# Loading attention vectors into one partition, and spreading them and the score rows with TensorE

**Trace summary.** One profiled execution on the slowest core, in us unless ns is written; L12 is line 12 of the kernel. 1 busy time (PEld: TensorE's weight loads), 2 busy tenths in 40 slices (PEclk: granted clock), 3 DMA queues, 4 the chain that ended last, 5 costly groups with the idle time before them and its releaser, 6 DMA issues.

```text
span 304.5 us, 6485 instructions; the slowest of 8 cores (298.0 to 304.5 us)
## 1 busy us (share of the span) xinstructions
PE 283.9 (93%) x2466; PEld 244.5 (80%) x2466; DVE 239.2 (79%) x521; ACT 216.7 (71%) x358; POOL 76.9 (25%) x113
## 2 busy tenths in 40 slices
PE   8599959999999999999999999997999999989886
PEld 6379939999999999999999998754666657667666
DVE  3488799999989899898998786763988889946442
ACT  3235489999888899888998864225769878599531
POOL 3023600232222202222112221130699200002020
PEclk9779997999999999999999999997999999999999
DMA  6999381662442353423440000005200000000001
GB/s 129 234 233 364 119 338 19 239 215 83 157 130 59 142 153 142 157 69 119 143 157 0 2 0 2 0 3 184 94 0 3 3 2 0 2 2 3 0 1 37
DMA packets 7791, 28.48 MB, mean 94 GB/s; under 512 B 1104, under 2 KB 3664, under 8 KB 5200
## 3 DMA queue, kind: packets, MB, share of 16 engines
q1 hardware_dynamic: 7760, 28.07, 28.9%
HBM read 27.80 MB, written 0.26 MB: 92 GB/s over the span
## 4 chain that ended last, share of the span: by engine, by line
PE 75%; DVE 9%; ACT 6%; issue 5%; DMA 3%; POOL 2%; SPq 0%; DVEq 0%; ACTq 0%
PE pa L499 26%; PE pt L413 10%; PE pq L413 9%; PE pq L584 6%; PE pq L436 6%; PE pa L599 5%; PE pt L531 4%; PE pt L542 3%; DMA att<-in_attn 3%; PE pa L713 2%; PE pq L693 2%; DVE ring L1132 2%; PE pa L565 1%; DVE edge_mask L1036 1%; ACT weight_a L813 1%
## 5 line engine op out<-in xcount | busy, mean ns | idle before, releaser
L499 PE MATMUL pa<-proj_a,weight_a 128*128 128x256 f32 x256 | 75.3, 294 | 0.7 <-DVE weight_b L1056 0.4
L499 PE MATMUL pa<-proj_b,weight_a 128*128 128x256 f32 x256 | 72.6, 284 | 0.0
L499 PE MATMUL pa<-proj_a,weight_b 128*128 128x256 f32 x256 | 72.6, 284 | 0.0
L499 PEld LDWEIGHTS pa<-proj_a,weight_a 128*128 128x128 f32 x256 | 49.3, 192 | 2.8 <-issue 2.7
L499 PEld LDWEIGHTS pa<-proj_b,weight_a 128*128 128x128 f32 x256 | 49.3, 193 | 0.0
L499 PEld LDWEIGHTS pa<-proj_a,weight_b 128*128 128x128 f32 x256 | 49.2, 192 | 0.0
L1056 DVE TENSOR_TENSOR weight_b<-pq,weight_a 128x1024 fp32r<-128x1024 f32 x32 | 39.2, 1224 | 6.6 <-ACT weight_a L813 6.3
L940 ACT ACTIVATE ring<-ring,least 128x1024 f32<-128x1024 f32 x32 | 36.9, 1155 | 6.0 <-DVE least L1132 6.0
L368 POOL TENSOR_TENSOR brstd<-own_var,minus_half 128x1 f32<-128x1 f32 x16 | 8.8, 550 | 121.7 <-DVE own_var L1087 121.7
L413 PE MATMUL pt<-ident,ring 128*128 128x128 f32 x256 | 35.8, 283 | 2.6 <-ACT ring L940 1.8
L413 PE MATMUL pq<-ident,edge 128*128 128x128 f32 x256 | 34.1, 278 | 3.5 <-ACT edge L834 3.2
(11 more groups left out here) (156 smaller groups left out, 526.1 us busy)
## 6 DMA issues: line engine op xcount, KB each, us to landing
adj_in<-in_adj SPq DMA_DIRECT2D x18, 1024.0 KB, 5.3
x_tile<-in_x SPq DMA_DIRECT2D x16, 128.0 KB, 3.7
w<-in_W SPq DMA_DIRECT2D x2, 1024.0 KB, 5.8
x_in_rows<-in_x SPq DMA_DIRECT2D x3, 512.0 KB, 11.0
x_in_rows<-in_x SPq DMA_DIRECT2D x2, 256.0 KB, 3.1
key_value<-in_Wkv SPq DMA_DIRECT2D x1, 512.0 KB, 11.6
last_rows<-in_late_rows SPq DMA_DIRECT2D x1, 512.0 KB, 4.7
w<-in_W SPq DMA_DIRECT2D x1, 256.0 KB, 5.4
```

What stands on the lines that cost most here:

```text
L499: last = pe.matmul(pa[:, t % 2, 0:D], weights[:, h, k * P:(k + 1) * P], rows[:, j, :], start=(j == 0 and i == 0), stop=(j == NT - 1 and i ...
```

**Old kernel.**

| | us |
|---|---|
| time, median of 3 runs | 305.11 (303.25 to 325.6) |
| the profiled execution | 306.32 |
| its span on the slowest core, core 6 | 304.5 |
| spans of cores 0 to 3 | 300.2, 303.1, 303.3, 298.1 |
| spans of cores 4, 5 and 7 | 301.1, 300.9, 298.0 |
| TensorE busy on core 6 | 283.9 (93%) |
| VectorE busy on core 6 | 239.2 (79%) |
| attention vectors, issue to landing, core 6 | 8.9 |

**Task.**

```python
h = relu(layernorm(x))                       # x: 2048 x 256
hW = h @ W                                   # 256 x 256
s1, s2 = hW @ attn[:256], hW @ attn[256:]    # attn: 512 x 1
e = leaky_relu(s1[:, None] + s2[None, :], 0.2)
p = softmax(where(adj > 0, e, -9e15), axis=1)        # 2048 x 2048
x = x + elu(p @ hW)
h = relu(layernorm(x))
# then one masked cross-attention layer: 8 heads, sources h, targets h_target,
# mask adj, followed by a 256-1024-256 GELU block
return x + layer(h, h_target, adj)
```

**Change tried.** The attention vectors are loaded as one row of 512 numbers into one partition (`att_row`), right after the first load of x. One matmul with a stationary row of -0.5 spreads them to 128 partitions of PSUM, and VectorE reads them there, with its factors multiplied by -2 to make up for it. Two of the nine first keep-warm products are taken out ahead of it. The rows of s2 are made by a transpose of the broadcast column, where a matmul with the identity made them.

```diff
@@ -104,7 +104,7 @@
         node_i, node = sb("node_i", [P, NT], I32), sb("node", [P, NT])
         targets, own_x = sb("targets", [P, TT, D]), sb("own_x", [P, TT, D])
         stats, mv, rstd = sb("stats", [P, NT, 6]), sb("mv", [P, NT, 2]), sb("rstd", [P, NT])
-        less_mean = sb("less_mean", [P, XG])
+        less_mean, att_row = sb("less_mean", [P, XG]), sb("att_row", [1, 2 * D])
         tstats, tmv, trstd = sb("tstats", [P, TT, 6]), sb("tmv", [P, TT, 2]), sb("trstd", [P, TT])
         least = sb("least", [P, 2 * QUAD, QUAD])
         recip = sb("recip", [P, TT, HEADS])
@@ -142,7 +142,7 @@
         edge = sb("edge", [P, SLOTS, N], scope=graph)
         a_only = ExitStack()
         w0 = sb("w0", [P, KC, AUG], scope=a_only)
-        att, junk = sb("att", [P, 2, D], scope=a_only), sb("junk", [P, D], scope=a_only)
+        junk = sb("junk", [P, D], scope=a_only)
         a_only.close()
         weight_a, weight_b = sb("weight_a", [P, PARTS, WIDE], F32R, graph), sb("weight_b", [P, PARTS, WIDE], F32R, graph)
         proj_a, proj_b = sb("proj_a", [P, NT, D], F32R, graph), sb("proj_b", [P, NT, D], F32R, graph)
...
@@ -280,9 +280,9 @@
                 sp.dma_start(x_in_rows[:, first:end, :], x[:, first:end, :]).then_inc(x_in[g], 16)
             load_group(0)
+            sp.dma_start(att_row[:], attn0.rearrange("n o -> o n")).then_inc(att_in, 16)
             load_group(1)
             sp.dma_start(w0[:, :, 0:D], W0).then_inc(w0_in, 16)
-            sp.dma_start(att[:].rearrange("p i d -> p (i d)"), attn0.rearrange("n o -> o n").broadcast_to([P, 2 * D])).then_inc(w0_in, 16)
             for g in range(2, len(X_GROUPS)):
                 load_group(g)
             sp.dma_start(target_rows[:], h_target).then_inc(target_in, 16)
@@ -413,6 +413,12 @@
                 return pe.transpose(dst, src, ident[:])
+            def spread_attention():
+
+                pe.wait_ge(att_in, 16)
+                pe.wait_ge(ones_made, 1)
+                pe.matmul(pa[:, 1, :], minus_half[0:1, 0:1].broadcast_to([1, P]), att_row[:], start=True, stop=True).then_inc(A_att, 1)
+
             def turn_pair(p):
                 for t in (2 * p, 2 * p + 1):
                     if t < XG:
@@ -442,7 +448,7 @@
                 after(pe, A_row, g - 1)
                 for k in range(XG):
                     t = g * XG + k
-                    last = pe.matmul(pa[:, g % 2, k * P:(k + 1) * P], s12[:, t, 1:2].broadcast_to([P, P]), ident[:], start=True, stop=True)
+                    last = turn(pa[:, g % 2, k * P:(k + 1) * P], s12[:, t, 1:2].broadcast_to([P, P]))
                 last.then_inc(A_spread, 1)
             def spread_lift():
@@ -605,7 +611,8 @@
                 turn_pair(2 * g)
                 turn_pair(2 * g + 1)
-            keep_warm(pa[:, 0, 0:D], 9)
+            keep_warm(pa[:, 0, 0:D], 7)
+            spread_attention()
             turn_pair(0)
             keep_warm(pa[:, 0, 0:D], 1)
             turn_pair(1)
@@ -1016,11 +1023,12 @@
             def attention_weights():
-                dve.wait_ge(w0_in, 32)
+                dve.wait_ge(w0_in, 16)
+                dve.wait_ge(A_att, 1)
                 for n in range(2 * KC):
                     c, i = divmod(n, 2)
                     after(dve, A_weights, n)
-                    dve.scalar_tensor_tensor(out=junk[:], in0=w0[:, c, 0:D], scalar=-1.0 if i else -ALPHA, in1=att[:, i, :], op0=ALU.mult, op1=ALU.mult,
+                    dve.scalar_tensor_tensor(out=junk[:], in0=w0[:, c, 0:D], scalar=2.0 if i else 2.0 * ALPHA, in1=pa[:, 1, i * D:(i + 1) * D], op0=ALU.mult, op1=ALU.mult,
                                              accum_out=w0[:, c, D + i:D + i + 1]).then_inc(A_weights, 1)
             def low_pair(p):
```

More of the change, by code:

```diff
@@ L181, in build @@
         x_loaded = [sem(f"x_loaded{i}") for i in range(X_SLOTS)]
-        w0_in, target_in, node_in, key_value_in, query_in, late_in, ffn_in, stored = sems(
-            "w0_in target_in node_in key_value_in query_in late_in ffn_in stored")
+        w0_in, att_in, target_in, node_in, key_value_in, query_in, late_in, ffn_in, stored = sems(
+            "w0_in att_in target_in node_in key_value_in query_in late_in ffn_in stored")
         ident_zeroed, ident_made, ones_made, node_made, bq_scaled, lift_made, own_masked, values_ready = sems(
             "ident_zeroed ident_made ones_made node_made bq_scaled lift_made own_masked values_ready")
-        A_weights, A_stats, A_aggr, A_var, A_root, A_shift, A_first_normed, A_normed, A_turned, A_hT, A_proj, A_high, A_low, A_scores, A_spread, A_row = sems(
-            "A_weights A_stats A_aggr A_var A_root A_shift A_first_normed A_normed A_turned A_hT A_proj A_high A_low A_scores A_spread A_row")
+        A_att, A_weights, A_stats, A_aggr, A_var, A_root, A_shift, A_first_normed, A_normed, A_turned, A_hT, A_proj, A_high, A_low, A_scores, A_spread, A_row = sems(
+            "A_att A_weights A_stats A_aggr A_var A_root A_shift A_first_normed A_normed A_turned A_hT A_proj A_high A_low A_scores A_spread A_row")
         B_mask, B_least, B_leaky, B_exp, B_T, B_a, B_b, B_av = sems("B_mask B_least B_leaky B_exp B_T B_a B_b B_av")
```

**Effect.** Change in run time: -1.1%.

The changed kernel took 301.9 us against 305.65 us of the kernel before (medians of 14 runs each); the ratio is 0.989, with a 95% interval of 0.9868 to 0.9911. The time lies in the predicted range; the gain is 3.4 us by the ratio and 3.75 us by the medians, where 5.6 us were predicted.

What follows compares the result with a forecast made beforehand. The wide 256 KB load was taken to bound the slowest core's first stage. Third pair at 14.7 us plus 282 to 284 us gives spans of 297 to 299 us, some 5.6 us shorter: 299.5 us predicted, range 296.5 to 303.5 us.

Steps and rivals of the forecast that it cites:

- the wide load bounds the first stage of the slow cores: First stage, slowest core: the load of 256 KB into 128 partitions sets when the third pair is projected, 20.77 us.
- the 5.20 us that VectorE waits for its data and the 3.64 us that TensorE does: Slowest core, first stage: VectorE idle 5.20 us for the attention vectors, then TensorE 3.64 us for the extra W0 columns.
- the lower clock is part of the price: Slowest core, first sixteen projections: TensorE returns from its idle time at the lower clock and takes 6.29 us.
- VectorE starts its products at 7.2 us, when W0 lands: Extra columns of W0: W0 issued at 1.64 us takes 5.4 us to land; products run from about 7.2 to 9.1 us.
- the sum: First stage: W0's issue and landing, VectorE's products to 9.1 us, then 5.6 us to the third pair at 14.7 us.
- the third pair comes at 14.7 us: Projection of the third pair of tiles: at 14.7 us, if its own load of x is there in time.
- its 5.6 us: Core 3's row of statistics and normalising before the third pair: 15.80 - 10.18 = 5.6 us, taken as unchanged.
- the rest keeps its length: From the third pair's start to the span's end: still 282 to 284 us, so the earlier start passes through.
- the transposes change nothing: Spread by transposes: the same shapes as before, so no change in time.
- The way to no gain that was feared: After the first projections: x lands late regardless, TensorE idles and drops to the lower clock; 305.5 us, no separate chance given.

**Why the gain came, and why it was smaller than forecast.**

**The main cause.** The kernel before loaded one row of 2 KB into 128 partitions, 256 KB in all, ahead of the x of tiles 4 to 15. From 6 to 9 us four of the eight cores moved under 100 GB/s with their DMA engines 0.85 to 1.06 busy, and the x behind the load came late: on core 1 at 13.20 us, and at 11.59 us in the changed kernel. VectorE works in program order, and on a core that waits for it the third pair of tiles (4 and 5) is projected 5.7 us after that x is there. On the slowest core TensorE was late as well and worked at the lower clock, which took 1.9 us more. With the wide load put back into the changed kernel, into a buffer that nobody reads, the time was 305.63 us, against 305.56 us of the kernel before measured beside it, and 301.9 us without it. Most of this seems to be the repeated row: with 256 KB of different rows in that place the ratio to the kernel before was 0.9921 (0.9887 to 0.9956), with the one row 1.0006 (0.9984 to 1.0027), and without either 0.989. The different rows came from another tensor, and that kernel ran on another chip beside the kernel before, so that the repetition alone makes the difference is likely and not shown. The transposes are the smaller part of the gain: 0.9 us of stage A on every core, and 1.0 us in the medians when they were made alone (304.52 against 305.56 us; the ratio's interval, 0.9953 to 1.0007, still holds no gain). From there to the changed kernel it is 304.52 - 301.9 = 2.6 us, and 305.63 - 301.9 = 3.7 us from the kernel with the unused load. These are two readings of what the load cost, 2.6 and 3.7 us, which the intervals do not part.

**That the wide load bounds the first stage of the slow cores:** right.

**That it does so by the 5.20 us that VectorE waits for its data and the 3.64 us that TensorE does:** this is the step that failed as a price. The waits were there, and on the slowest core, core 6, the chain did run through them: the third pair came 1.9 us later than the x alone would have let it. But the wait for the vectors ran beside a second one, for x: on core 1 of the kernel before the x came at 13.20 us, after the products for the columns were done. In the kernel with the unused wide load nobody waited for it, the sixteen first projections took 3.65 to 3.73 us on every core, and the time was that of the kernel before: without the wait and with the load nothing is gained. A view that names what ended each idle time is right about each single wait, and silent about the one that comes next.

**That the lower clock is part of the price:** right, but not tied to the vectors. Before the change the granted clock of the slowest core was 0.50 from 12 to 18 us, and its sixteen projections took 6.29 us, where 3.65 us is the full rate. With the unused wide load TensorE's gap lay behind those projections, 4.09 us of it in wait for x on core 0; the clock was 0.50 from 17 to 20 us, and from the third pair to the first transpose of stage B it took 22.59 us, where all cores of the changed kernel took 20.87 to 20.90 us. The load opens the gap in both: by the late vectors ahead of the projections, or by the late x behind them. In the changed kernel the longest wait of TensorE there was 2.20 us, and its clock stayed at 1.00 on all cores from 9 to 18 us.

**That VectorE starts its products at 7.2 us, when W0 lands:** too early by 0.5 to 1.8 us. They started at 7.73 to 9.03 us. On six of the eight cores the last to come was the matmul that spreads the vectors. TensorE came to it at 6.49 to 7.79 us, after seven keep-warm products, and its 512 columns took 1.12 us. W0, issued at 1.94 to 2.04 us and landed 4.9 to 6.0 us later, was about where the sum had it; the sum left out TensorE. On cores 1, 3 and 7 this cost nothing, as VectorE waited for x right behind the products. With the matmul three products earlier VectorE started at 7.40 to 7.98 us and the kernel took 302.9 us, but TensorE was then at about half rate for longer on five cores.

**That the third pair comes at 14.7 us:** this is the term that was mis-sized; it came at 15.92 to 17.29 us, and at 17.10 us on the slowest core. On cores 1, 3, 6 and 7 VectorE was idle 0.6 to 2.0 us for x, which the sum had let be there in time. On cores 0, 2 and 5 TensorE was the limit: the x of tiles 2 and 3 was used only from 6.4 to 6.7 us, the sixteen first projections began at 11.0 to 11.3 us and took 3.65 us, and the third pair came right after, at about 16 us. On core 4 it was the late spread. The forecast had taken its 5.6 us from core 3 of the kernel before, where VectorE was the limit all along.

**That the rest keeps its length, and that the transposes change nothing:** the first holds for stage B and all behind it, 260.2 to 262.5 us before and 260.5 to 262.6 us after. The second is wrong: "the same shapes" was read as the same work. Four spreads took 1.05 us as matmuls and 0.60 us as transposes, and stage A became 0.9 us shorter on every core. This error and the one in the third pair had opposite signs. By the prediction's own terms the third pair of the slowest core would have moved by 20.77 - 14.7 = 6.1 us, of which the forecast took 5.6 us. Between the slowest cores of the two traces it moved by 3.7 us, the transposes added 0.9 us, and the stretch behind them, which differs from core to core, came out 0.7 us longer: 3.9 us less span. That the total is no further from the forecast is in part luck, as the unforeseen 0.9 us made up for some of the missing 2.4 us.

**The way to no gain that was feared,** that x comes late, TensorE idles behind the first projections and drops to the lower clock there, for a time of 305.5 us, did not happen in the changed kernel. It did in the kernel with the unused wide load, at 305.63 us.

Not settled: why one row read 128 times took longer. Nothing here tells whether the memory is slow at serving one place, or the cores disturb each other. It was also not tried what the second such load costs (the scale and bias rows, 256 KB from one row of 2 KB, behind the x loads).

**What to carry to other kernels.**

A vector needed on every partition was cheaper here loaded once and spread by an engine that was busy with nothing useful, with large loads behind it in the queue. The price of a load is read from when the next ones land, not only from who waits for it. Before a wait is priced, look at what the same engine needs next and when that lands: here a wait of 4 to 5 us had the x behind it, 2 to 3 us later. With eight cores, read the traffic of every core over the stretch in question, since the slowest sets the time, and here one core moved a quarter of what its neighbour did.

**What the runs showed of the hardware.**

- Equal programs shared the memory very unequally. From 6 to 9 us of the kernel before, cores 0 and 1 moved 371 and 83 GB/s, cores 2 and 3 90 and 366, cores 4 and 5 89 and 259, cores 6 and 7 87 and 324, with the DMA engines 0.85 to 1.07 busy: in each pair of neighbours one was slow. Without the wide load it was still so, but less: 339 and 168, 288 and 184, 182 and 321, 251 and 179 GB/s. The Trainium skill, page "HBM Reference", section "Specifications (TRN2)", says that two cores share a memory domain and that with both streaming each gets about 358 GB/s. If neighbours are such pairs, which no run here shows, the trace comes near it for the faster core, 371, and differs in the rest: the neighbour had a quarter of that, and the four sums are 348 to 456 GB/s.
- A load of 128 rows of 2 KB landed 4.9 to 5.8 us after its issue when the rows were different, and after 6.3 to 9.0 us when it was one row 128 times, both issued fifth. The load of one row 128 times issued second landed after 4.5 to 6.2 us, so the place counts too.
- A float32 transpose of 128x128 took about 0.11 us in a row of them where a float32 matmul of the same shape took 0.22 us (starts 0.44 and 0.89 us apart for four, in the chain of waits).
- Early matmuls ran at about half rate where the granted clock in the windows says 1.00. The spreading matmul took 1.12 us on the eight cores of the changed kernel, and 2.07 us on five cores of the kernel with it three products earlier, where the windows from 5.2 to 7.2 us read 1.00 too. The Trainium skill, page "TensorE: Matmul & The Clock Gate", section "Part 1: The HAM clock gate (the "warmup" mystery)", says that the clock has two levels, 1.2 and 2.4 GHz, and that the recorded clock events are not always reliable; 2.07 over 1.12 is 1.85, which fits a change between the two levels that the recorded clock does not show. For the first microseconds the durations are the better witness.
